# Layer 0 attention: unpadded keys, each head's scores as a 64-row matmul into its own bank, copies by ScalarE alone

## The chip, the cores and the metric

The kernel runs on one core of one Trainium2 chip. The metric is device time in microseconds (us), from launch to end; three runs are shown for the kernel before. A core has five engines that run side by side and wait for each other through semaphores: TensorE (PE; its weight loads are listed apart as PEld), VectorE (DVE), ScalarE (ACT), GpSimd (POOL) and SyncE (SP), which issues the DMAs. Matmul results land in PSUM, a memory of eight banks of 512 fp32 columns, from which VectorE and ScalarE copy them on to SBUF.

## The reference

Two transformer layers over 8 sequences of 256 rows, 512 wide. Layer 0 is causal attention with 32 query heads and 8 key heads of 16 dimensions, followed by a layer norm, a feed-forward with a routed low-rank part, and another layer norm. Layer 1 is attention with heads of 128 dimensions and a wide feed-forward; it is not touched here. What is changed computes these lines, per sequence:

```python
xq = apply_rotary_emb((x @ Wq).reshape(b, s, 32, 16))
xk = apply_rotary_emb((x @ Wk).reshape(b, s, 8, 16))        # each key head serves 4 query heads
scores = jnp.einsum('bqhd,bkhd->bhqk', xq, xk) / math.sqrt(16)
scores = jnp.where(causal, scores, -jnp.inf)
probs = jax.nn.softmax(scores, axis=-1)
out = jnp.einsum('bhqk,bkhd->bqhd', probs, xv)
```

## The kernel before

Layer 0 (`layer0`) handles the 8 sequences as 8 batches, numbered 0 to 7, and within a batch the 32 heads as 16 pairs, numbered 0 to 15. Two heads that share a key head make a pair (`i`), two pairs a key head (`g = i // 2`). Every engine has its own program with the same skeleton: a `prologue`, `batch(b, heads, tails)` for each batch, an `epilogue`. In a batch the attention of batch `b` runs pair by pair, and between the pairs stand pieces of two other batches: the projections, rotations and transposes of batch `b + 1` ("heads") and the output projection, norms and feed-forward of batch `b - 1` ("tails"). The order of the pieces is written out by hand with `if i == ...`, for each engine apart. Batches 0 and 1 are written out, batches 2 to 6 are one hardware loop on TensorE and VectorE (2 to 5 on ScalarE), batch 7 is written out again. So TensorE and VectorE jump back at the starts of batches 3, 4, 5 and 6.

Precision: queries and keys are split in a high and a low part. A head's 16 dimensions become 64 rows (high and low of the query against high and low of the key), so two heads fill 128 rows of `QT`, 64 each. `KZ` holds each key head twice with zeros: in columns 0 to 255 rows 0 to 63 hold the keys and the rest is zero, in columns 256 to 511 it is the other way round. One matmul over 128 rows thus yields the scores of both heads side by side.

One pair goes through these steps; the lines are those of the profile:

- `scores` (TensorE, L301 and L302): queries 128 to 255 against all 256 keys, both heads in one 512-column matmul into PSUM bank `2 * st`; queries 0 to 127 against keys 0 to 127 in one of 256 columns into bank `2 * st + 1` (`st = i % 2`). The scores of pair `i + 2` are issued while pair `i` is being finished, and wait until both banks are free, that is until both copies of `turned(i)` are done (`pT0_done`, `pT1_done`).
- `mask_scores` (VectorE, L828 and four times L835): mask, negate and take the minimum of each row.
- `exponentials` (ScalarE, four times L622).
- `turn` (TensorE, L309, L310, L313): six 128x128 transposes of the weights into the same two banks, four into the first, two into the second, with a semaphore step after each bank.
- `turned`: ScalarE copies the first bank, 512 columns (L629), and VectorE the second, 256 columns (L842), to `pT`. On ScalarE `turned(i)` stands ahead of `exponentials(i + 1)`; on VectorE it stands behind `mask_scores(i + 1)`.
- `weigh` (TensorE, L327 and L330): weights times values, in matmuls of 32 output partitions at different places of the array; fp32, two passes each.

`keys_turned` brings the transposed keys from PSUM into `KZ`: ScalarE copies rows 0 to 63 (L612, `kz_top`), VectorE then rows 64 to 127 (L820, `kz_bottom`), four times a batch. The `pool.memset` of L1182 zeroes `KZ` once. Other lines that the prediction names: L24 to L26 are the three products of a split matmul (`product`), L407 is the transpose of the routing weights in pair 11, for which VectorE's `sparsemax` of pair 10 (L908 to L924) is needed, L634 ScalarE's copy of the weighted values.

Of the kernel before, what the change touches and what calls it, by code (L numbers as in the profile page):

```python
# [5 lines left out]
F32 = mybir.dt.float32  # L6
# [26 lines left out]
def layer0(nc, xT_in, x_in_t, w_qkv, w_o, w_base, w_lr, w_lb, b_base_row, b_router_row, cos_t, sin_t, mask_t, ident_t,  # L33
# [9 lines left out]
    with ExitStack() as ctx:  # L43
# [6 lines left out]
        def pair(name, shape):  # L50
# [17 lines left out]
        KZ = sb("KZ", [P, G, 2, S], F32R)  # L68
# [3 lines left out]
        pT = sb("pT", [P, 2, 6 * P])  # L72
# [21 lines left out]
        qt_done, kz_top, kz_bottom, v_set, s_done, masked = (  # L94
            sem("qt_done"), sem("kz_top"), sem("kz_bottom"), sem("v_set"), sem("s_done"), sem("masked"))
        exp_done, p_turned, pT0_done, pT1_done, pv_done, ot_done = (
            sem("exp_done"), sem("p_turned"), sem("pT0_done"), sem("pT1_done"), sem("pv_done"), sem("ot_done"))
# [116 lines left out]
        def _(pe):  # L214
# [16 lines left out]
            def keys_values(n, t):  # L231

                if t == 0:
                    wait(pe, kz_top, 4 * n)
                    wait(pe, kz_bottom, 4 * n)
# [6 lines left out]
            def turn_queries(n, k, t):  # L242

                wait(pe, q_lo, 2 * n + 1 + t)
                if (k, t) == (0, 0):
                    wait(pe, added, 4 * n - 7)
                    wait(pe, kz_top, 4 * n - 1)
                    wait(pe, kz_bottom, 4 * n - 1)
# [6 lines left out]
                elif (k, t) == (2, 1):  # L255
                    wait(pe, added, 4 * n - 4)
                    wait(pe, kz_top, 4 * n + 2)
                    wait(pe, kz_bottom, 4 * n + 2)
# [13 lines left out]
            def turn_keys(n, k, t):  # L272
# [4 lines left out]
                elif (k, t) == (0, 1):  # L277
                    wait(pe, x1_hi, 2 * n - 3)
                    wait(pe, kz_top, 4 * n + 1)
                    wait(pe, kz_bottom, 4 * n + 1)  # L280
# [10 lines left out]
            def scores(n, i):  # L291

                N, st, g = NP * n + i, i % 2, i // 2
                if i % 4 == 0:
                    wait(pe, qt_done, 8 * n + QI[i // 4, 1] + 1)
                if i % 8 == 0:
                    wait(pe, kz_top, 4 * n + 2 * (i // 8) + 2)
                    wait(pe, kz_bottom, 4 * n + 2 * (i // 8) + 2)
                wait(pe, pT0_done, N - 1)
                wait(pe, pT1_done, N - 1)  # L300
                pe.matmul(bank[:, 2 * st, :], QT[:, i, P:S], KZ[:, g], start=True, stop=True)  # L301
                pe.matmul(bank[:, 2 * st + 1, 0:S], QT[:, i, 0:P], KZ[:, g, :, 0:P], start=True, stop=True).then_inc(s_done, 1)  # L302

            def turn(n, i):
# [3 lines left out]
                for h in range(2):  # L308
                    pe.transpose(bank[:, 2 * st, h * S:h * S + P], p[:, st, h, 2 * P:3 * P], ident[:])  # L309
                    mm = pe.transpose(bank[:, 2 * st, h * S + P:(h + 1) * S], p[:, st, h, 0:P], ident[:])  # L310
                mm.then_inc(p_turned, 1)
                for h in range(2):
                    mm = pe.transpose(bank[:, 2 * st + 1, h * P:(h + 1) * P], p[:, st, h, P:2 * P], ident[:])  # L313
                mm.then_inc(p_turned, 1)

            def weigh(n, i):

                N, st, g = NP * n + i, i % 2, i // 2
                wait(pe, pT0_done, N + 1)
                wait(pe, pT1_done, N + 1)  # L320
# [4 lines left out]
                for h in range(2):  # L325
                    j = 2 * (i % 2) + h
                    pe.matmul(bank[VC * j:VC * (j + 1), OB, 0:S], V[:, 0, g], pT[:, st, h * S:(h + 1) * S], start=True, stop=False)  # L327
                for h in range(2):
                    j = 2 * (i % 2) + h
                    mm = pe.matmul(bank[VC * j:VC * (j + 1), OB, P:S], V[:, 1, g], pT[:, st, 4 * P + h * P:4 * P + (h + 1) * P],  # L330
# [10 lines left out]
            def turn_outputs(m, t):  # L341

                wait(pe, o_out, G * m + G)
                if t == 0:
                    wait(pe, x2_lo, 2 * m)
                    wait(pe, kz_top, 4 * m + 7, 4 * B)
                    wait(pe, kz_bottom, 4 * m + 7, 4 * B)
# [21 lines left out]
            def turn_x1(m, t):  # L369

                wait(pe, normed, 4 * m + 1 + t)
                if t == 0:
                    wait(pe, kz_top, 4 * m + 9, 4 * B)
                    wait(pe, kz_bottom, 4 * m + 9, 4 * B)
# [15 lines left out]
            def base(m, t, part):  # L390
# [4 lines left out]
                if part == 0:  # L395
                    if t == 0:
                        wait(pe, q_parts, 2 * m + 6, 2 * B)
                    wait(pe, kz_top, 4 * m + (8, 10)[t], 4 * B)
                    wait(pe, kz_bottom, 4 * m + (8, 10)[t], 4 * B)
# [183 lines left out]
        def _(act):  # L583
# [1552 lines left out]
```

## Time and profile before

| what | us |
|---|---|
| device time, three runs | 2332.35 median (2330.53 to 2336.29) |
| span of the profiled execution | 2333.2 |
| of it, layer 0 up to its last attention pair | about 605 |
| TensorE busy over the span | 2210.4 (95%) |
| VectorE busy | 1603.0 (69%) |
| ScalarE busy | 1072.6 (46%) |

The span runs from the first to the last instruction of the program. The page gives no other time of that execution; the span lies 0.9 us above the median of the runs. A busy TensorE means that an instruction is in its pipeline, not that it runs at its peak. Up to about 605 us TensorE is busy 528.96 of 605 us, with a mean granted clock of 0.94; from there to the end 1681.47 of 1728.20 us, with 0.99. VectorE and ScalarE are busier in layer 0 (405.50 and 376.03 of 605 us) than their shares of the whole span say.

### The profile page before, as it was taken

How to read it: one execution, taken by the hardware profiler on the slowest of the kernel's cores; microseconds unless marked ns; L12 is line 12 of the kernel's file. 1: busy time of each engine (PE TensorE's matmuls, PEld its weight loads, DVE VectorE, ACT ScalarE, POOL GpSimd, SP SyncE). 2: the span in 40 equal slices, each digit the busy share in tenths (PEclk: the TensorE clock that was granted, in tenths of full speed). 3: DMA queues.
4: the chain of work that ended last, by engine and by line, in shares of the span. 5: the costliest groups of instructions: out<-in, count | busy, mean ns of one | idle time of the engine just before them, and what ended most of it. 6: DMA issues, size and time to landing. Idle time of an engine off the chain costs nothing. (4 is left out here: it accounts for less than half of the span.)

```text
span 2333.2 us, 45098 instructions
## 1 busy us (share of the span) xinstructions
PE 2210.4 (95%) x14400; PEld 1921.7 (82%) x14400; DVE 1603.0 (69%) x4994; ACT 1072.6 (46%) x2782; POOL 795.9 (34%) x621
## 2 busy tenths in 40 slices
PE   6899888988779999999999999999999999899998
PEld 4677666766579999999999999999999997788886
DVE  5577666767567777777777777777778886433336
ACT  3766656666334444444444444444444444222222
POOL 2444323431133443443443434434434333211011
PEclk8999989999889999999999999999999999999999
DMA  2100111012160000000000100000000000000001
GB/s 86 55 29 19 46 46 46 0 37 73 45 275 0 18 28 0 18 27 0 18 27 0 45 0 18 27 0 18 27 0 18 0 0 28 19 27 19 26 18 72
DMA packets 19868, 73.34 MB, mean 31 GB/s; under 512 B 2624, under 2 KB 3136, under 8 KB 17600
## 3 DMA queue, kind: packets, MB, share of 16 engines
q1 hardware_dynamic: 19776, 72.36, 8.8%
q8 instruction: 27, 0.44, 0.1%
q14 instruction: 65, 0.53, 0.1%
HBM read 55.57 MB, written 16.78 MB: 31 GB/s over the span
## 5 line engine op out<-in xcount | busy, mean ns | idle before, releaser
L1468 ACT ACTIVATE a_q_hi<-kept_rows 128x512 fp32r<-128x512 f32 x128 | 81.3, 635 | 403.2 <-POOL kept_rows L1270 401.1
L1455 ACT ACTIVATE kept_rows<-kept_rows,a_nmax 128x128 f32<-128x128 f32 (+1 forms) x512 | 227.0, 445 | 65.2 <-DVE a_nmax L1542 63.7
L26 PE MATMUL a_bank<-a_XT_hi,a_Wq_lo 128*128 (+1 forms) x896 | 253.6, 283 | 0.0
L24 PE MATMUL a_bank<-a_XT_hi,a_Wq_hi 128*128 (+1 forms) x896 | 253.6, 283 | 0.0
L25 PE MATMUL a_bank<-a_XT_lo,a_Wq_hi 128*128 (+1 forms) x896 | 253.6, 283 | 0.0
L1270 POOL TENSOR_TENSOR kept_rows<-kept_rows,a_tmp 128x512 f32<-128x512 f32 x127 | 164.5, 1295 | 191.4 <-DVE a_tmp L1562 191.4
L24 PE MATMUL a_bank<-a_Wo_hi,a_o_hi 128*128 128x512 f32 x512 | 205.5, 401 | 1.1 <-DVE a_o_lo L1520 1.1
L1668 POOL TENSOR_TENSOR a_k<-a_k,a_tmp 128x256 f32<-128x256 f32 x64 | 47.2, 738 | 452.2 <-DVE a_tmp L1562 452.2
L622 ACT ACTIVATE l_p<-l_p,l_nmax 128x256 f32<-128x256 f32 (+1 forms) x512 | 190.2, 447 | 22.9 <-DVE l_nmax L835 22.9
L26 PE MATMUL a_bank<-a_Wo_hi,a_o_lo 128*128 128x512 f32 x512 | 199.8, 390 | 0.0
L25 PE MATMUL a_bank<-a_Wo_lo,a_o_hi 128*128 128x512 f32 x512 | 199.5, 390 | 0.0
L1272 POOL TENSOR_TENSOR a_q_lo<-kept_rows,a_q_hi 128x512 fp32r<-128x512 f32 x127 | 164.8, 1297 | 94.6 <-ACT a_q_hi L1468 94.6
L835 DVE CUSTOM_DVE_ANT_0 l_p<-l_bank,kept_mask 128x256 f32<-128x256 f32 (+1 forms) x512 | 151.9, 353 | 38.6 <-issue 37.4
L1553 DVE TENSOR_SCALAR kept_rows<-kept_rows,a_rinv 128x128 f32<-128x128 f32 (+1 forms) x512 | 169.4, 389 | 4.5
L24 PEld LDWEIGHTS a_bank<-a_XT_hi,a_Wq_hi 128*128 128x128 f32 x896 | 172.0, 192 | 0.0
L25 PEld LDWEIGHTS a_bank<-a_XT_lo,a_Wq_hi 128*128 128x128 f32 x896 | 172.0, 192 | 0.0
L26 PEld LDWEIGHTS a_bank<-a_XT_hi,a_Wq_lo 128*128 128x128 f32 x896 | 172.0, 192 | 0.0
L1956 DVE TENSOR_TENSOR f_h_lo<-f_h,f_h_hi 128x512 fp32r<-128x512 f32 x64 | 47.2, 778 | 175.5 <-ACT f_h_hi L1875 175.3
L1520 DVE TENSOR_TENSOR a_o_lo<-a_bank,a_o_hi 128x512 fp32r<-128x512 f32 x128 | 88.2, 690 | 93.8 <-ACT a_o_hi L1443 83.0
L1542 DVE CUSTOM_DVE_ANT_0 kept_rows<-a_bank,kept_mask 128x128 f32<-128x128 f32 (+1 forms) x512 | 151.2, 351 | 0.6 <-PE a_bank L26 0.6
L1583 DVE TENSOR_TENSOR a_pT_lo<-a_bank,a_pT_hi 128x512 fp32r<-128x512 f32 x192 | 120.6, 683 | 26.8 <-ACT a_pT_hi L1475 26.8
L1561 DVE TENSOR_TENSOR a_tmp<-a_bank,kept_sin 64x512 f32<-64x512 f32 (+1 forms) x192 | 116.0, 604 | 2.6
(271 smaller groups left out, 6719.6 us busy)
## 6 DMA issues: line engine op xcount, KB each, us to landing
kept_stage<-w_attn SPq DMA_DIRECT2D x7, 1536.0 KB, 6.0
kept_stage<-w_attn SPq DMA_DIRECT2D x8, 1024.0 KB, 4.8
kept_raw<-w_ffn SPq DMA_DIRECT2D x8, 513.0 KB, 3.4
kept_rows<-xT SPq DMA_DIRECT2D x8, 512.0 KB, 5.7
l_X<-x SPq DMA_DIRECT2D x8, 512.0 KB, 4.0
x<-l_X SPq DMA_DIRECT2D x16, 256.0 KB, 2.0
x2T_hi<-kept_stage SPq DMA_DIRECT2D x8, 512.0 KB, 4.0
x2T_lo<-kept_stage SPq DMA_DIRECT2D x8, 512.0 KB, 5.2
```

The costliest lines, as they stand in the source:

```text
L24: pe.matmul(out, w[0], x[0], start=first, stop=False)
L25: pe.matmul(out, w[0], x[1], start=False, stop=False)
L26: return pe.matmul(out, w[1], x[0], start=False, stop=last)
L622: act.activation(t, t, ACT.Exp, bias=nmax[:, st, j:j + 1], scale=-1.0).then_inc(exp_done, 1)
L835: dve.tensor_tensor_reduce(t, src, msk, -SCALE, BIG, ALU.add, ALU.min, nmax[:, st, j:j + 1]).then_inc(masked, 1)
L1270: eng.tensor_tensor(q32[:, hs, :], q32[:, hs, :], tmp[:, hs, :], ALU.add).then_inc(q_rot, 1)
L1272: eng.tensor_tensor(q[1][:, hs, :], q32[:, hs, :], q[0][:, hs, :].bitcast(F32), ALU.subtract).then_inc(q_lo, 1)
L1455: act.activation(t, t, ACT.Exp, bias=nmax[:, j:j + 1], scale=-1.0, accum_out=rsum[:, j:j + 1]).then_inc(exp_done, 1)
L1542: dve.tensor_tensor_reduce(t, src, msk, -SCALE, BIG, ALU.add, ALU.min, nmax[:, j:j + 1]).then_inc(masked, 1)
L1553: dve.tensor_scalar(t, t, rinv[:, half * HG + h:half * HG + h + 1], None, ALU.mult).then_inc(p_ready, 1)
L1561: dve.tensor_tensor(tmp_t[0:64], src[64:128], s_lo, ALU.mult)
L1583: dve.tensor_tensor(pT[1][:, c], bank[:, S0 + i, :], pT[0][:, c].bitcast(F32), ALU.subtract).then_inc(pT_lo, 1)
```

## The change

- `KZ`, with its zeros, becomes `KT2`, half the size: rows 0 to 63 and rows 64 to 127 both hold the keys, in the same columns. The `memset` of `KZ` goes.
- `scores` becomes four matmuls over 64 rows: the first head uses rows 0 to 63, the second rows 64 to 127, and each writes into a bank of its own, 256 columns and then 128 columns behind them. In the built program they carry the tile size 64x128 at the row positions 0 and 64; all other matmuls keep theirs (128x128, and 128x32 in `weigh`).
- `turn` follows that layout: three transposes to each bank, and one semaphore step at the end.
- `turned` is done by ScalarE alone, 768 columns from two banks in one instruction; the copy on VectorE goes, and so does its semaphore.
- `keys_turned` is done by ScalarE alone, all 128 rows in one instruction; the copy on VectorE goes. One semaphore, `k_set`, takes the place of `kz_top` and `kz_bottom`.

```diff
-        KZ = sb("KZ", [P, G, 2, S], F32R)
+        KT2 = sb("KT2", [P, G, S], F32R)
...
-                wait(pe, pT0_done, N - 1)
-                wait(pe, pT1_done, N - 1)
-                pe.matmul(bank[:, 2 * st, :], QT[:, i, P:S], KZ[:, g], start=True, stop=True)
-                pe.matmul(bank[:, 2 * st + 1, 0:S], QT[:, i, 0:P], KZ[:, g, :, 0:P], start=True, stop=True).then_inc(s_done, 1)
+                wait(pe, pT_done, N - 1)
+                for h in range(2):
+                    rows_h = slice(64 * h, 64 * h + 64)
+                    pe.matmul(bank[:, 2 * st + h, 0:S], QT[rows_h, i, P:S], KT2[rows_h, g], start=True, stop=True)
+                for h in range(2):
+                    rows_h = slice(64 * h, 64 * h + 64)
+                    mm = pe.matmul(bank[:, 2 * st + h, S:S + P], QT[rows_h, i, 0:P], KT2[rows_h, g, 0:P], start=True, stop=True)
+                mm.then_inc(s_done, 1)
...
                 for h in range(2):
-                    pe.transpose(bank[:, 2 * st, h * S:h * S + P], p[:, st, h, 2 * P:3 * P], ident[:])
-                    mm = pe.transpose(bank[:, 2 * st, h * S + P:(h + 1) * S], p[:, st, h, 0:P], ident[:])
+                    pe.transpose(bank[:, 2 * st + h, 0:P], p[:, st, h, 2 * P:3 * P], ident[:])
+                    pe.transpose(bank[:, 2 * st + h, P:S], p[:, st, h, 0:P], ident[:])
+                for h in range(2):
+                    mm = pe.transpose(bank[:, 2 * st + h, S:S + P], p[:, st, h, P:2 * P], ident[:])
                 mm.then_inc(p_turned, 1)
-                for h in range(2):
-                    mm = pe.transpose(bank[:, 2 * st + 1, h * P:(h + 1) * P], p[:, st, h, P:2 * P], ident[:])
-                mm.then_inc(p_turned, 1)
...
-                act.activation(KZ[0:64, 4 * k:4 * k + 4, 0, tok(t)], bank[0:64, KB[k, t], :].rearrange("p (j t) -> p j t", j=4),
-                               ACT.Copy).then_inc(kz_top, 1)
+                act.activation(KT2[:, 4 * k:4 * k + 4, tok(t)], bank[:, KB[k, t], :].rearrange("p (j t) -> p j t", j=4),
+                               ACT.Copy).then_inc(k_set, 1)
...
-                wait(act, p_turned, 2 * N + 1)
+                wait(act, p_turned, N + 1)
                 wait(act, pv_done, N - 1)
-                act.activation(pT[:, st, 0:4 * P], bank[:, 2 * st, :], ACT.Copy).then_inc(pT0_done, 1)
+                act.activation(pT[:, st], bank[:, 2 * st:2 * st + 2, 0:3 * P], ACT.Copy).then_inc(pT_done, 1)
...
-            def turned(n, i):
-
-                N, st = NP * n + i, i % 2
-                wait(dve, p_turned, 2 * N + 2)
-                wait(dve, pv_done, N - 1)
-                dve.tensor_scalar(pT[:, st, 4 * P:6 * P], bank[:, 2 * st + 1, 0:S], 1.0, None, ALU.mult).then_inc(pT1_done, 1)
...
-            pool.memset(KZ[:].bitcast(F32), 0.0).then_inc(zeroed, 1)
```

Three places show how the instructions stand. On TensorE, in pair 11 of the looped batches, before; `l_hw` are the routing weights, `l_p` the softmax weights:

```order
L407 MATMUL l_bank<-kept_ident,l_hw 128x128
L301 MATMUL l_bank<-l_KZ,l_QT 128x512 [waits l0_pT1_done,l0_pT0_done]
L302 MATMUL l_bank<-l_KZ,l_QT 128x256
L327 MATMUL l_bank<-l_pT,l_V 32x256 [waits l0_pT1_done,l0_pT0_done]
L327 MATMUL l_bank<-l_pT,l_V 32x256
L330 MATMUL l_bank<-l_pT,l_V 32x128 x2
L309 MATMUL l_bank<-kept_ident,l_p 128x128 [waits l0_exp_done]
```

The same place in the changed kernel (line numbers shift with the code):

```order
L401 MATMUL l_bank<-kept_ident,l_hw 128x128
L297 MATMUL l_bank<-l_KT,l_QT 128x256 [waits l0_pT_done]
L297 MATMUL l_bank<-l_KT,l_QT 128x256
L300 MATMUL l_bank<-l_KT,l_QT 128x128 x2
L324 MATMUL l_bank<-l_pT,l_V 32x256 [waits l0_pT_done]
L324 MATMUL l_bank<-l_pT,l_V 32x256
L327 MATMUL l_bank<-l_pT,l_V 32x128 x2
L308 MATMUL l_bank<-kept_ident,l_p 128x128 [waits l0_exp_done]
```

Nothing changes its place on TensorE: two score matmuls become four, and the wait for two copies becomes the wait for one.

On VectorE, from the routing logits of pair 9 to the start of `sparsemax` in pair 10, before (the four masking steps between are L835; the last of them stands here):

```order
L894 TENSOR_TENSOR l_z<-l_bank,l_b_router 128x16 [waits l0_lr_done]
L820 CAST l_KZ<-l_bank 64x4x128 [waits l0_s_done,l0_kz_top,l0_k_turned]
L828 MEMSET l_gate 128x1 [waits l0_gate_passed,l0_s_done]
L835 ISA l_p,l_nmax<-l_bank,kept_mask 128x128
L842 TENSOR_SCALAR l_pT<-l_bank 128x256 [waits l0_pv_done,l0_p_turned]
L850 RECIPROCAL l_rinv<-l_bank 128x8 [waits l0_o_out,l0_oT_turned,l0_o_turned]
L852 TENSOR_TENSOR l_Oat<-l_bank,l_rinv 128x2x64 [waits l0_rinv_done]
L908 MEMSET l_gate 128x1 [waits l0_routing_steps]
```

And now:

```order
L874 TENSOR_TENSOR l_z<-l_bank,l_b_router 128x16 [waits l0_lr_done]
L815 MEMSET l_gate 128x1 [waits l0_gate_passed,l0_s_done]
L822 ISA l_p,l_nmax<-l_bank,kept_mask 128x128
L830 RECIPROCAL l_rinv<-l_bank 128x8 [waits l0_o_out,l0_oT_turned,l0_o_turned]
L832 TENSOR_TENSOR l_Oat<-l_bank,l_rinv 128x2x64 [waits l0_rinv_done]
L888 MEMSET l_gate 128x1 [waits l0_routing_steps]
```

The two copies L820 and L842 are gone from VectorE, and nothing else moved.

On ScalarE, pair 13 before:

```order
L607 ACTIVATE l_QT<-l_bank 128x4x128 [waits l0_s_done,l0_q_turned]
L629 ACTIVATE l_pT<-l_bank 128x512 [waits l0_pv_done,l0_p_turned]
L622 ACTIVATE l_p<-l_p,l_nmax 128x256 [waits l0_masked]
L622 ACTIVATE l_p<-l_p,l_nmax 128x128 [waits l0_masked]
L634 ACTIVATE l_ot<-l_bank 128x256 [waits l0_o_turned,l0_pv_done]
```

And now:

```order
L601 ACTIVATE l_QT<-l_bank 128x4x128 [waits l0_s_done,l0_q_turned]
L623 ACTIVATE l_pT<-l_bank 128x768 [waits l0_pv_done,l0_p_turned]
L616 ACTIVATE l_p<-l_p,l_nmax 128x256 [waits l0_masked]
L616 ACTIVATE l_p<-l_p,l_nmax 128x128 [waits l0_masked]
L628 ACTIVATE l_ot<-l_bank 128x256 [waits l0_o_turned,l0_pv_done]
```

The order is the same; the copy ahead of the exponentials of the next pair has 768 columns in place of 512.

## Rows read from the trace of the kernel before

**Rows 1.** The page's first line:

```profile
span 2333.2 us, 45098 instructions
```

**Rows 2.** Waits up to 605 us: who for whom, total us, times, longest:

```profile
PE l_bank L301 <- DVE l_pT L842: 36.7, 31, 5.9
```

**Rows 3.** Groups by line, up to 605 us: count, busy us, mean ns, idle before:

```profile
L634 ACT ACTIVATE l_ot<-l_bank 128x256 f32<-128x256 f32 x64 | 24.6, 385 | 55.4 <-PE l_bank L330 50.1 <-issue 5.2
```

**Rows 4.** Timeline, batch 2, pairs 11 and 12: start us, us, idle before in brackets:

```profile
220.74 1.49 ACT L622 ACTIVATE l_p<-l_p,l_nmax 128x256 f32<-128x256 f32 x4 [1.91 <-DVE l_nmax L835]
221.39 0.42 DVE L842 TENSOR_SCALAR l_pT<-l_bank 128x256 f32<-128x256 f32 x1
221.96 0.49 PE L301 MATMUL l_bank<-l_KZ,l_QT 128*128 128x512 f32 x1 [1.25 <-DVE l_pT L842]
...
224.02 0.48 PE L309 MATMUL l_bank<-kept_ident,l_p 128*128 128x128 f32 x1
```

**Rows 5.** Timeline, batch 5, start of pair 12:

```profile
457.28 0.33 PE L309 MATMUL l_bank<-kept_ident,l_p 128*128 128x128 f32 x1
```

**Rows 6.** Pairs 11 and 12 of batches 2, 5: us, busy by engine, PEclk, DMA:

```profile
217.54:230.04 12.50, 10.80 (x61) 7.64 (x59) 8.36 (x40) 6.26 (x14) 3.05 (x2) 0.86 0.00 1
451.59:462.54 10.95, 9.28 (x61) 6.69 (x59) 8.35 (x40) 6.26 (x14) 3.09 (x2) 1.00 0.00 1
```

**Rows 7.** Timeline, start of batch 3, pair 0 to the start of pair 1:

```profile
248.26 0.06 DVE L828 MEMSET l_gate<- 128x1 f32 x1 [7.86 <-issue]
...
248.76 1.49 ACT L622 ACTIVATE l_p<-l_p,l_nmax 128x256 f32<-128x256 f32 x4 [2.71 <-DVE l_nmax L835]
...
253.23 0.42 PE L309 MATMUL l_bank<-kept_ident,l_p 128*128 128x128 f32 x1
```

**Rows 8.** Timeline, start of batch 5, pair 0:

```profile
404.79 0.59 ACT L629 ACTIVATE l_pT<-l_bank 128x512 f32<-128x512 f32 x1
...
406.89 0.77 PE L301 MATMUL l_bank<-l_KZ,l_QT 128*128 128x512 f32 x1 [5.17 <-DVE l_pT L842]
```

**Rows 9.** Timeline, batch 2, pair 13 to the start of pair 14:

```profile
230.73 0.60 ACT L629 ACTIVATE l_pT<-l_bank 128x512 f32<-128x512 f32 x1 [0.76 <-PE l_bank L310]
...
231.22 1.48 ACT L622 ACTIVATE l_p<-l_p,l_nmax 128x256 f32<-128x256 f32 x4
231.52 0.47 PE L301 MATMUL l_bank<-l_KZ,l_QT 128*128 128x512 f32 x1 [0.31 <-DVE l_pT L842]
...
232.81 0.33 PE L309 MATMUL l_bank<-kept_ident,l_p 128*128 128x128 f32 x1
```

**Rows 10.** Timeline, batch 2, pair 8 to the start of pair 9:

```profile
205.76 1.48 ACT L622 ACTIVATE l_p<-l_p,l_nmax 128x256 f32<-128x256 f32 x4
...
208.20 0.33 PE L309 MATMUL l_bank<-kept_ident,l_p 128*128 128x128 f32 x1
```

**Rows 11.** Timeline of TensorE, batch 5, pairs 9 and 10, full clock:

```profile
445.15 0.48 PE L301 MATMUL l_bank<-l_KZ,l_QT 128*128 128x512 f32 x1
445.48 0.28 PE L302 MATMUL l_bank<-l_KZ,l_QT 128*128 128x256 f32 x1
445.68 0.63 PE L327 MATMUL l_bank<-l_pT,l_V 128*32 128x256 f32 x4
446.14 0.39 PE L330 MATMUL l_bank<-l_pT,l_V 128*32 128x128 f32 x4
...
446.62 0.27 PE L310 MATMUL l_bank<-kept_ident,l_p 128*128 128x128 f32 x1
446.73 0.27 PE L309 MATMUL l_bank<-kept_ident,l_p 128*128 128x128 f32 x1
...
448.96 0.40 PE L301 MATMUL l_bank<-l_KZ,l_QT 128*128 128x512 f32 x1
449.20 0.28 PE L302 MATMUL l_bank<-l_KZ,l_QT 128*128 128x256 f32 x1
449.32 0.40 PE L24 MATMUL l_bank<-l_Wb_hi,l_x1T_hi 128*128 128x512 f32 x1
```

More of the change, by code:

```diff
@@ L233, in keys_values @@
                 if t == 0:
-                    wait(pe, kz_top, 4 * n)
-                    wait(pe, kz_bottom, 4 * n)
+                    wait(pe, k_set, 4 * n)
                 for kt in range(KT):
@@ L246, in turn_queries @@
                     wait(pe, added, 4 * n - 7)
-                    wait(pe, kz_top, 4 * n - 1)
-                    wait(pe, kz_bottom, 4 * n - 1)
+                    wait(pe, k_set, 4 * n - 1)
                 elif (k, t) == (1, 0):
@@ L256, in turn_queries @@
                     wait(pe, added, 4 * n - 4)
-                    wait(pe, kz_top, 4 * n + 2)
-                    wait(pe, kz_bottom, 4 * n + 2)
+                    wait(pe, k_set, 4 * n + 2)
                 elif (k, t) == (3, 0):
@@ L278, in turn_keys @@
                     wait(pe, x1_hi, 2 * n - 3)
-                    wait(pe, kz_top, 4 * n + 1)
-                    wait(pe, kz_bottom, 4 * n + 1)
+                    wait(pe, k_set, 4 * n + 1)
                 elif (k, t) == (1, 0):
@@ L318, in weigh @@
                 N, st, g = NP * n + i, i % 2, i // 2
-                wait(pe, pT0_done, N + 1)
-                wait(pe, pT1_done, N + 1)
+                wait(pe, pT_done, N + 1)
                 if i == 0:
@@ L372, in turn_x1 @@
                 if t == 0:
-                    wait(pe, kz_top, 4 * m + 9, 4 * B)
-                    wait(pe, kz_bottom, 4 * m + 9, 4 * B)
+                    wait(pe, k_set, 4 * m + 9, 4 * B)
                 else:
@@ L814, in rotate_keys @@
                 mm.then_inc(k_parts, 1)
-            def keys_turned(n, k, t):
-                wait(dve, k_turned, 4 * n + 2 * k + t + 1)
-                wait(dve, kz_top, 4 * n + 2 * k + t + 1)
-                wait(dve, s_done, NP * n - NP + 8 * k + 8 if not (isinstance(n, int) and n == 0) else 0)
-                dve.tensor_copy(KZ[64:128, 4 * k:4 * k + 4, 1, tok(t)], bank[64:128, KB[k, t], :].rearrange("p (j t) -> p j t", j=4))\
-                    .then_inc(kz_bottom, 1)
             def mask_scores(n, i):
@@ L949, in batch @@
                         mask_scores(n, i + 1 - NP)
-                    turned(b, i)
                     if i == 8:
@@ L1068, in _ @@
             wait(dve, dve_zeroed, 1)
-            wait(dve, zeroed, 3)
+            wait(dve, zeroed, 2)
             wait(dve, consts_in, 16 * 3)
@@ L1180, in epilogue @@
                 rescale(m, 1, 1)
-            pool.memset(KZ[:].bitcast(F32), 0.0).then_inc(zeroed, 1)
             pool.memset(V[:], 0.0).then_inc(zeroed, 1)
             pool.memset(mhalf[:], -0.5).then_inc(zeroed, 1)
+            wait(pool, zeroed, 2)
+            pool.memset(V[:, :, :, HD:HD + 1], 1.0).then_inc(zeroed, 1)
             wait(pool, zeroed, 3)
-            pool.memset(V[:, :, :, HD:HD + 1], 1.0).then_inc(zeroed, 1)
-            wait(pool, zeroed, 4)
             prologue(0)
```

36 lines of the change are left out of this document (12 added, 24 removed).

## The prediction

> **What bounds the kernel now.** I went from the page to the waits, then into the timeline of the places that the waits name. The change touches layer 0 only, the first 605 of 2333.2 us [rows 1]; what it saves there should carry through, since the later layers start from what layer 0 finishes. The list of waits puts one wait on top for TensorE: scores that wait for VectorE's copy of the turned weights, 31 times, 36.7 us in all [rows 2]. That copy does the smaller share of the work, 256 of 768 columns, but it stands in VectorE's queue behind the masking of the next pair, so it is late wherever VectorE was held up by something else. The timeline shows two such places in each batch. In pair 11 TensorE sits idle for 1.25 us before scores, until the copy L842 is done [rows 4]: VectorE comes from the long sparsemax. At the jump back of the loop VectorE stands still for 7.86 us for which the profile shows no releaser ("issue") [rows 7], and scores wait 5.17 us in a row of the same kind [rows 8]. In the other pairs TensorE mostly runs through: in pair 8 the exponentials of pair 9 end at 205.76 + 1.48 = 207.24, and TensorE comes to turn them at 208.20, 0.96 us later [rows 10]. There a faster VectorE gains nothing and a slower ScalarE costs nothing, as long as it is slower by less than 0.96.
>
> **The change part by part.** The sum is made against the span, 2333.2, which lies 0.9 above the median of the runs.
>
> First, pairs 11 and 12 of batches 1 to 6. With VectorE's copy gone, scores of pair 11 no longer wait. The next late thing is the exponentials of pair 12, which end at 220.74 + 1.49 = 222.23 [rows 4]; TensorE starts to turn 0.11 after such an end (231.22 + 1.48 = 232.70, start 232.81 [rows 9]). They come earlier too: sparsemax and the masking ahead of them stand behind the copy of pair 10 on VectorE, 0.42 [rows 4]. (The key copy there goes as well, but the division L850 in between waits for a transpose, so I count only the 0.42.) New start of pair 12: 222.23 - 0.42 + 0.11 = 221.92 in place of 224.02, a gain of 2.10. And pairs 11 and 12 took 12.50 us at a mean granted clock of 0.86 in batch 2, but 10.95 at 1.00 in batch 5 [rows 6]: after the idle time the clock was at its lower level, 1.2 GHz in place of 2.4, for a while. Batches 1 to 4 show this, 5 and 6 don't. At full clock pair 12 takes 462.54 - 457.28 = 5.26 [rows 5, 6], against 230.04 - 224.02 = 6.02; with less idle time I expect 5.26 everywhere, another 0.76. So a batch with the low clock gains 2.86 and comes to 9.64; the two without come to the same 9.64 and gain 1.31. Together 4 x 2.86 + 2 x 1.31 = 14.1. If the clock still drops, it is 4 x 2.10 + 2.6 = 11.0.
>
> Second, the jumps back, four of them. VectorE's 7.86 stay. Scores of pair 2 then wait for ScalarE's copy, and the next late thing is the exponentials of pair 1, which need VectorE's masking after the jump: 248.76 + 1.49 + 0.11 = 250.36 in place of 253.23 [rows 7]. VectorE reaches the jump 0.43 later (the copy of pair 15 delays ScalarE's part of the x2 split by that; the next paragraph has the 0.43), so 2.87 - 0.43 = 2.44 are gained. In batch 5 ScalarE itself is late: its copy ends at 405.38, then at 405.38 + 0.43 + 0.21 = 406.02, scores start 0.15 behind that, 406.17 in place of 406.89 [rows 8]: 0.72. Batch 6 is like batch 3, batch 4 between the two (1.6). Sum 7.2; without the delay it would be about 9, and it is nothing if the reload grows by as much.
>
> Third, ScalarE's longer copy. 256 columns take 385 ns [rows 3], 512 take 0.60 us [rows 9]: 0.21 more for 256 more, so 768 take about 0.81. It also starts two transposes later, 2 x 0.11 [rows 11]. So the copy ends 0.43 later, and with it the exponentials behind it in ScalarE's queue. This costs nothing where TensorE is late by 0.96, and all of it where TensorE waits: scores of pair 13 start 0.19 after ScalarE's copy (VectorE's ends about then too), and pair 14 starts 0.11 after its exponentials [rows 9]. Pairs 13 and 14 of a batch are of this kind: 0.43 and, where ScalarE is late anyway, 0.21 more; pair 15 waits for VectorE's copy like pair 11 and gives back some 0.26 (an estimate). That is 0.38 x 6 batches = 2.3. In batch 0 nothing fills the gaps, and I count eight pairs with such a wait: 8 x 0.43 = 3.4. Batch 7 has waits of both kinds, about zero.
>
> Fourth, the score matmuls. The trace has no matmul over 64 rows; the nearest are weigh's, 32 columns of the array wide. Their four passes of 256 columns take 446.14 - 445.68 = 0.46 [rows 11]. A plain fp32 pass of 128 columns takes 0.11 (446.62 to 446.73), so four of 256 one after another would take 0.88: they run two at a time. I take it that two halves of rows do the same. But changing the shape costs: scores' second matmul is followed after 0.12 by one of its own shape (449.20 to 449.32), after 0.20 by weigh (445.48 to 445.68), so a change costs 0.08; and where scores' weights were not loaded ahead, the first matmul takes 0.33 instead of 0.24, so a load in the open costs 0.09. Now: change 0.08, load 0.09, 256 columns 0.12, 128 columns 0.06, change 0.08, in all 0.43. Before: 0.33 + 0.20 = 0.53 with the open load, 0.24 + 0.20 = 0.44 without. I count 4 pairs a batch of the first kind that don't wait, 24 x 0.10 = 2.4 gained; the others gain nothing.
> The Trainium skill, "TensorEngine Tiling (Array Packing)", Key Properties, says that changing the tiling mode drains the engine while different tiles load and multiply in parallel. By its drain this change, which adds a third change of mode to each pair, would be a loss; by its parallel tiles a gain; the rows above price both, and they nearly cancel.
>
> Bounds of that: if the change into the 64-row shape were free, another 0.08 x 72 pairs (12 in each of six batches run without a wait) = 6 are gained. If the 128-column matmuls ran in two passes of 0.11 like weigh's, 0.16 x 72 = 12 are lost. The first rival holds the other end.
>
> Key copies: ScalarE's has as many columns as before, so I count nothing; VectorE's went from under TensorE's cover. The memset ran in the first microseconds while TensorE waited for data: nothing.
>
> Sum: 2333.2 - 14.1 - 7.2 + 2.3 + 3.4 - 2.4 = 2315.2, say 2315.
>
> **The rivals.** (a) The two halves run one after the other. Then 0.18 of streaming and one more open load, 0.09, come to each of 72 pairs: 0.27 x 72 = 19 lost in place of 2.4 gained, 2315.2 + 2.4 + 19 = 2337; with the loads overlapped, 0.18 x 72 = 13 and 2331. I take 2334, which is no change. For it: the trace has no row of this shape. Against it: weigh's pairs.
> (b) Slower: the copy on ScalarE alone becomes what every pair waits for. Place: L629's successor ahead of the next exponentials. Price 0.43 a pair. It decides once the 0.96 of slack in pairs like 8 is used up, say because ScalarE's other copies fall behind too. If it did so in all 96 pairs of batches 1 to 6, of which 12 are counted above: 2315.2 + 0.43 x 84 + the 7.2 of the jumps = 2359. Against it: 0.43 is under half of that slack.
> The Trainium skill, the same page, PSUM Bottleneck, advises to use both ScalarE and VectorE to empty PSUM; by that rule this change goes the wrong way, and the time is that of this rival. The trace bears it out for pairs 13 and 14 only.
> (c) The change does what it says, but the waits only move: the clock still falls in pairs 11 and 12 (14.1 becomes 11.0), and the jump back takes all of its 7.2 again: 2315.2 + 3.1 + 7.2 = 2325.5.
>
> **How the numbers follow.** The forecast has 0.60, (a) 0.21, (b) 0.08, (c) 0.11. The forecast's own range is 2304 (6 from a free change of shape, 5 from jumps and clock) to 2326. The range to hold the time 8 times in 10 takes in (c) and (a) and leaves out (b) and the tails: 2304 to 2336. A measurement of this kernel tells about 0.3%, 7 us, from no change; faster means under 2325, slower over 2339. Faster: 0.60 x 0.95 + 0.11 x 0.45 + 0.21 x 0.05 = 0.63. Slower: 0.08 + 0.21 x 0.35 + 0.01 = 0.16. Same: 0.21.
>
> **What would show it.** In the profile after: the wait of scores for VectorE is gone; in pair 11 no idle time before scores, pairs 11 and 12 together 9.6 us with the clock at 1.00; at the jumps TensorE waits before pair 1's transposes, not before scores, for about 2.4 us less in all in batches 3 and 6; ScalarE's copy takes 0.81; pair 13 is 0.43 longer. The two 64-row matmuls of a kind start within 0.02 of each other; a start 0.12 apart is rival (a). If the copy's line shows up as the releaser of most scores, it is (b). I am wrong if the gain lies elsewhere than in pairs 11, 12 and the jumps, or if layer 1 starts as late as before.

## The result and the profile after

The changed kernel takes 2304.49 us (median of 4 runs, 2301.06 to 2306.32) against 2333.36 (2330.53 to 2336.29): a ratio of 0.988, interval 0.9866 to 0.9894. 29 us are gained where 18 were forecast; the time lies 0.5 us above the low end of the range, 2304. The profiled execution, the shortest of the four, went from 2333.2 [rows 1] to this, on the page's first line:

```profile
span 2299.3 us, 44939 instructions
```

Of the 33.9 us, 32.6 are gained by the start of layer 0's last pair (602.4 before, 569.8 after). The table gives the time from one batch's first transpose of softmax weights to the next batch's, which compares the kernels stage by stage; the last column runs from batch 7's first to the last pair's.

| us | 0 | 1 | 2 | 3 | 4 | 5 | 6 | 7 |
|---|---|---|---|---|---|---|---|---|
| before | 60.64 | 67.96 | 68.21 | 78.70 | 78.57 | 75.24 | 74.62 | 55.88 |
| after | 59.02 | 66.14 | 67.13 | 69.45 | 71.53 | 69.61 | 67.12 | 58.27 |

The gain sits in batches 3 to 6, those that begin with a jump back, and by pairs it comes in two pieces:

| us (pair 0 of each batch; then pairs 11 and 12 together) | 1 | 2 | 3 | 4 | 5 | 6 |
|---|---|---|---|---|---|---|
| pair 0, before | 4.72 | 4.81 | 13.81 | 13.74 | 13.39 | 12.41 |
| pair 0, after | 4.75 | 5.58 | 7.85 | 8.38 | 8.03 | 5.61 |
| 11 + 12, before | 12.55 | 12.50 | 12.50 | 12.50 | 10.94 | 11.05 |
| 11 + 12, after | 9.76 | 9.82 | 9.77 | 9.76 | 9.77 | 9.83 |

**Pairs 11 and 12** give 13.3 us. The window of [rows 6] for batch 2 (us, then busy time by engine, granted clock, DMA), and pair 11 in TensorE's timeline (start, us, idle before):

```profile
214.53:224.34 9.81, 9.30 (x64) 6.56 (x62) 7.47 (x37) 6.47 (x14) 2.94 (x2) 1.00 0.00 1
```

```profile
214.53 0.33 PE L308 MATMUL l_bank<-kept_ident,l_p 128*128 128x128 f32 x1
...
217.25 0.39 PE L297 MATMUL l_bank<-l_KT,l_QT 64*128 64x256 f32 x2
...
218.90 0.33 PE L308 MATMUL l_bank<-kept_ident,l_p 128*128 128x128 f32 x1 [0.44 <-ACT l_p L616]
```

Scores (L297, L301 before) no longer show idle time for a copy, where [rows 4] have 1.25; the next late thing is the exponentials, as the prediction said, and they cost 0.44. The clock stays at its upper level (1.00, where it was 0.86).

**The jumps back** give 23.5 us in pair 0 of batches 3 to 6. Batch 3 after, beside [rows 7]:

```profile
234.26 1.29 DVE L867 TENSOR_TENSOR kept_stage<-l_bank,kept_stage 128x512 fp32r<-128x512 f32 x2 [2.24 <-ACT kept_stage L634]
235.47 0.42 DVE L822 CUSTOM_DVE_ANT_0 l_p<-l_bank,kept_mask 128x256 f32<-128x256 f32 x1
235.50 0.06 DVE L815 MEMSET l_gate<- 128x1 f32 x1
...
236.11 0.38 ACT L628 ACTIVATE l_ot<-l_bank 128x256 f32<-128x256 f32 x1 [0.91 <-issue]
238.13 0.42 ACT L596 ACTIVATE l_V<-l_v 128x256 f32<-128x256 f32 x1 [1.64 <-issue]
```

L867 is the last instruction of VectorE's loop, L815 and L822 its first: masking follows without a gap, where the kernel before stood still for 7.86 ("issue", no releaser). ScalarE, which jumps back at batches 3, 4 and 5, still has two such gaps, 0.91 and 1.64. Where VectorE's went, the list of DMA queues has a hint: the instructions come by DMA, in transfers of about 8 KB (0.53 MB in 65). Queue 14 over the whole span, before, after:

```profile
q14 instruction: 65, 0.53, 0.1%
```

```profile
q14 instruction: 43, 0.35, 0.1%
```

TensorE's largest waits after, up to 600 us (total, times, longest), beside [rows 2]:

```profile
PE l_bank L297 <- ACT l_pT L623: 18.8, 25, 1.9
PE l_bank L308 <- ACT l_p L616: 7.9, 28, 1.8
```

### The profile page after: what moved, and what is told of

Its sections match the earlier page's. It is cut to its first block and busy times, and to the rows that moved or that the text cites. A ratio compares the mean times of both kernels' runs of the same rounds, so it can differ in the third digit from the quotient of the medians.

```text
span 2299.3 us, 44939 instructions
## 1 busy us (share of the span) xinstructions
PE 2194.2 (95%) x14656; PEld 1908.8 (83%) x14656; DVE 1536.6 (67%) x4834; ACT 1098.8 (48%) x2782; POOL 791.8 (34%) x620
## 5 line engine op out<-in xcount | busy, mean ns | idle before, releaser
L822 DVE CUSTOM_DVE_ANT_0 l_p<-l_bank,kept_mask 128x256 f32<-128x256 f32 (+1 forms) x512 | 151.4, 353 | 99.0 <-issue 99.0
L623 ACT ACTIVATE l_pT<-l_bank 128x768 f32<-128x768 f32 x128 | 104.1, 813 | 81.2 <-PE l_bank L311 80.6
```

The costliest lines, as they stand in the source:

```text
L623: act.activation(pT[:, st], bank[:, 2 * st:2 * st + 2, 0:3 * P], ACT.Copy).then_inc(pT_done, 1)
L822: dve.tensor_tensor_reduce(t, src, msk, -SCALE, BIG, ALU.add, ALU.min, nmax[:, st, j:j + 1]).then_inc(masked, 1)
```

## The experiments

The theories on the jumps were three. A place is the number of an instruction in its engine's program. S: the standstill went because VectorE's loop got shorter (363 instructions before, 302 after, counted in the built program). P: because the loop lies at other places of VectorE's program (574 to 936 before, 492 to 793 after; 82 instructions ahead of it went too). T: because VectorE no longer copies. They are told apart with waits for a semaphore that was set long ago: they do nothing but take up places, two waits to an instruction.

**1. The loop as long as before, at its new place.** In VectorE's `batch`, at the end of each pair:

```diff
+                    if not isinstance(b, int) and i < 15:
+                        for _ in range(10 if i == 4 else 8):
+                            wait(dve, consts_in, 16 * 3)
```

> The changed kernel with 61 instructions more in VectorE's loop (122 waits for a semaphore that was set long ago, two to an instruction), spread over pairs 0 to 14 of the looped batches; the loop has 363 instructions again, as in the kernel before, and begins where the changed kernel's begins. Theory S (VectorE's standstill of 7.4 us at each jump back went because the loop became shorter): the standstill is back, 7 us or more at batches 3, 4, 5 and 6, pair 0 of each goes from 7.5 to 11 us or more, and the time rises by 14 to 25 us against the changed kernel, to 2318 to 2330. Theory P (it went because the loop begins at another place of the program): no standstill, 2305 plus at most 4 for the waits. Theory T (it went because VectorE no longer copies the turned weights, whatever its program's length): no standstill, the same 2305 to 2309.

Measured: 2315.55 us, ratio 0.9933 (0.9913 to 0.9953). There is a standstill, but of 3.0 to 3.5 us at batches 3 to 5:

```profile
240.08 0.06 DVE L815 MEMSET l_gate<- 128x1 f32 x1 [3.02 <-issue]
311.11 0.06 DVE L815 MEMSET l_gate<- 128x1 f32 x1 [3.51 <-issue]
```

No theory had that: T falls, S gets half of its standstill.

**2. The short loop at the old place.** In VectorE's program, ahead of the first batch:

```diff
             prologue(0)
+            for _ in range(164):
+                wait(dve, consts_in, 16 * 3)
             wait(dve, tables_in, 16 * 5)
```

> The changed kernel with 82 instructions more on VectorE ahead of layer 0's first batch (164 waits already met, in a stretch where VectorE is idle for 6 us), so that its loop of 302 instructions begins as many instructions into the program as the loop of the kernel before. Theory S: no standstill at the jumps, within 3 us of the changed kernel. Theory P: the standstill of about 7 us is back at batches 3 to 6, and the time rises by 14 to 25 us, to 2318 to 2330. Theory T: as S.

Measured: 2327.49 us, ratio 0.9982 (0.9973 to 0.9992). The standstill is back, 302 instructions or not. Batch 3, the gap, pair 0 as a window, and queue 14 over the span:

```profile
246.38 0.06 DVE L815 MEMSET l_gate<- 128x1 f32 x1 [7.69 <-issue]
```

```profile
236.94:250.55 13.61, 6.53 (x41) 4.48 (x40) 4.09 (x22) 5.37 (x12) 0.00 (x0) 0.83 0.46 158
```

```profile
q14 instruction: 64, 0.52, 0.1%
```

So the place decides: where the loop begins and, by run 1, where it ends. At the old place the whole change is worth some 0.2%: most of its gain came with the 82 instructions that it removed ahead of the loop.

**3. Score matmuls over 128 rows.**

```diff
-                    rows_h = slice(64 * h, 64 * h + 64)
+                    rows_h = slice(0, P)
```

> The changed kernel with its four score matmuls of each pair over all 128 rows instead of 64 (so the two heads' scores are added to each other, which the reference does not do; all else is the same). They keep the array's whole shape and run one after the other. If the halves side by side are worth their streaming (0.22 to 0.27 us a pair less, by rows of the trace of before), scores to weigh goes from 0.38 to about 0.5 us, and about 72 pairs in layer 0 cost 0.1 to 0.15 each: 7 to 11 us more. If the change of shape eats it, as the rows of pairs 9 and 10 say, the time stays within 3 us. If a change of shape costs more than that, it falls by 5 us or more.

Measured: 2305.97 us, ratio 0.9887 (0.987 to 0.9903), the time of the changed kernel. The groups of the first score line (count, busy, mean ns), changed kernel and this one:

```profile
L297 PE MATMUL l_bank<-l_KT,l_QT 64*128 64x256 f32 x256 | 49.6, 384 | 19.1 <-ACT l_pT L623 18.8
```

```profile
L297 PE MATMUL l_bank<-l_KT,l_QT 128*128 128x256 f32 x256 | 58.3, 309 | 19.4 <-ACT l_pT L623 19.4
```

A 64-row matmul lasts longer by itself, 384 ns, but two of them take 0.39 together in the timeline (203.10 is the start of the second kind):

```profile
202.88 0.39 PE L297 MATMUL l_bank<-l_KT,l_QT 64*128 64x256 f32 x2
203.10 0.22 PE L300 MATMUL l_bank<-l_KT,l_QT 64*128 64x128 f32 x2
203.26 0.62 PE L324 MATMUL l_bank<-l_pT,l_V 128*32 128x256 f32 x4
```

```profile
205.80 0.50 PE L297 MATMUL l_bank<-l_KT,l_QT 128*128 128x256 f32 x2
206.14 0.34 PE L300 MATMUL l_bank<-l_KT,l_QT 128*128 128x128 f32 x2
206.41 0.63 PE L324 MATMUL l_bank<-l_pT,l_V 128*32 128x256 f32 x4
```

The halves run at the same time: scores to weigh is 0.38 against 0.61. About half of that goes into the change of shape ahead of scores (in pair 7, 0.39 from the matmuls ahead to scores against 0.29). What is left is 4.00 against 4.12 us in pair 7, and the batches without a standstill (1, 2) are longer by 0.41 and 0.26 here. Too little for the whole time to show.

**4. The copy by two engines again** (384 columns each, VectorE's behind its masking as before):

```diff
-                act.activation(pT[:, st], bank[:, 2 * st:2 * st + 2, 0:3 * P], ACT.Copy).then_inc(pT_done, 1)
+                act.activation(pT[:, st, 0], bank[:, 2 * st, 0:3 * P], ACT.Copy).then_inc(pT_done, 1)
...
+                dve.tensor_scalar(pT[:, st, 1], bank[:, 2 * st + 1, 0:3 * P], 1.0, None, ALU.mult).then_inc(pT1_done, 1)
```

> The changed kernel with the second bank of the turned weights (384 of the 768 columns) copied by VectorE again, behind its masking, as the kernel before did with 256. VectorE's loop has 334 instructions. If what pairs 11 and 12 gained comes from ScalarE copying alone, pairs 11 and 12 go back from 9.8 to between 11 and 12.5 us, 6 times 1.2 to 2.7 us, with scores waiting for VectorE; pairs 13 to 15 and 8 and 9 give 0.4 us each back. At the jumps: theory T has 5 to 6 us more in pair 0 of batches 3 to 6 in any case; theories S and P only if VectorE's standstill is back, which shows as idle time without a releaser ahead of the masking. Sum without the standstill 2308 to 2318, with it 2325 to 2340.

Measured: 2317.71 us, ratio 0.9939 (0.9923 to 0.9956). TensorE's first wait is the old one:

```profile
PE l_bank L299 <- DVE l_pT L832: 24.6, 31, 3.0
```

Pairs 11 and 12 take 10.95 instead of 9.82 in batch 2. But pairs 8 and 9 take 7.98 instead of 8.30, pair 0 of batch 2 4.75 instead of 5.58, pair 13 2.83 instead of 3.15 and batch 7 56.01 instead of 58.27; pair 15 is the other way round, 3.70 instead of 3.15. So ScalarE alone wins pairs 11, 12 and 15 and loses several others. Batch 2 as a whole is 67.28 against 67.13. The standstill, now 3.4 to 3.7 us, makes the difference of the two times:

```profile
239.32 0.06 DVE L818 MEMSET l_gate<- 128x1 f32 x1 [3.44 <-issue]
```

**5. The kernel before, moved.** Run 2's edit in the kernel before, with 100 waits.

> The kernel before, with 50 instructions more on VectorE ahead of layer 0's first batch (100 waits already met, in a stretch where VectorE is idle for 6 us); its loop of 363 instructions begins 624 instructions into the program instead of 574. So far the standstill was 7.5 to 7.9 us for a loop over places 574 to 936 of the program, 7.2 to 7.7 for 574 to 875, 3.4 to 3.7 for 554 to 887, 3.0 to 3.5 for 492 to 854, and none for 492 to 793. Theory B (the program comes in blocks of equal length; the jump is free where the loop lies in two neighbouring blocks; a boundary lies a few places behind 574 and the next ones every 256): 624 to 986 lies in two blocks, the standstill goes, pair 0 of batches 3 to 6 falls from 13 to 8 or 9 us, and the time falls by 14 to 22 us, to 2311 to 2319, without any part of the change. Rival S (the length decides alone): the standstill stays at 7.5, the time at 2331 to 2335. The Trainium skill, Runtime: NRT & Kernel Launch, Instruction fetch mechanics, says that the instruction memory holds two lines of 256 instructions each and that a taken branch to a target outside of them has to wait for a fetch; theory B is that rule.

Measured: 2314.74 us, ratio 0.9934 (0.9918 to 0.9951): over half of the change's gain with no part of it. But the standstill is shortened, not gone:

```profile
242.08 0.06 DVE L828 MEMSET l_gate<- 128x1 f32 x1 [2.38 <-issue]
317.46 0.06 DVE L828 MEMSET l_gate<- 128x1 f32 x1 [3.33 <-issue]
```

The time was as expected and the reason not quite: blocks of 256 don't fit.

**6. ScalarE's loop moved by 40, in the changed kernel.** Ahead of ScalarE's prologue:

```diff
+            for _ in range(80):
+                wait(act, consts_in, 16 * 3)
             prologue(0)
```

> The changed kernel with 40 instructions more on ScalarE ahead of its prologue (80 waits already met, in a stretch where ScalarE is idle for 5 us); its loop of 262 instructions begins at place 356 instead of 316. In the changed kernel ScalarE stands still for 0.9 us ahead of its first and for 1.6 to 2.2 us ahead of its second instruction of batches 3, 4 and 5. Theory B, if ScalarE's boundaries lie where VectorE's do: a boundary lies a few places behind 318, the loop's first instructions stand in front of it and the rest behind; moved by 40, the loop begins well inside a block, both standstills go, pair 0 of batches 3, 4 and 5 falls from 7.9 to 8.4 us to 5.6 to 6.0, and the time falls by 6 to 9 us below the changed kernel, to 2295 to 2299. Rival: ScalarE's standstill belongs to every jump, or to the transfers of the other engines at that time: it stays, and the time is 2304 to 2306.

Measured: 2293.44 us, ratio 0.9848 (0.9832 to 0.9865), a little better than expected. Pair 0 is 5.57 to 5.62 us in batches 3 to 6, and no "issue" is left on ScalarE there.

**7. ScalarE's loop written out.**

```diff
-            with act.Fori(2, B - 2) as b:
+            for b in range(2, B - 2):
                 batch(b, True, True)
```

> The changed kernel with ScalarE's batches 2 to 5 written out, without its loop in layer 0. Theory B: without a jump there is no standstill of ScalarE at batches 3 to 5; pair 0 there is 5.6 to 6.0 us, and the time 2295 to 2299, as with the moved loop. Rival (code without a jump is fetched no earlier, and the transfers of the other engines hold it up): standstills of 1 to 2 us stay somewhere in each batch, and the time is within 3 us of the changed kernel or above it.

Measured: 2293.06 us, ratio 0.9852 (0.9834 to 0.987): the same as run 6. Code without a jump has no standstill here.

**8. VectorE's loop moved further.** Run 2's edit and 100 waits more, ahead of VectorE's first wait for data.

> The changed kernel with 132 instructions more on VectorE ahead of layer 0's first batch (82 where they stood in the run with the moved loop, and 50 ahead of the first work that needs data), so that its loop of 302 instructions lies at places 624 to 925. Moved by 82 it stood still for 7.2 to 7.7 us. Theory B: 624 to 925 lies in two neighbouring blocks, the standstill is gone again, and from batch 2 to batch 7 the lengths are those of the changed kernel (67 to 71.5 us); the time is 2305 plus at most 6 for the waits in the prologue. Rival (the further back the loop, the longer the jump takes; or any added instruction ahead disturbs it): a standstill of 7 us or more, 2325 or above.

Measured: 2304.18 us, ratio 0.9894 (0.9874 to 0.9913). Moved by 82 it stands still, by 132 it doesn't: no gap ahead of L815 in any batch. What counts is neither the distance nor the added instructions, but the place. VectorE's first instruction in batch 3:

```profile
237.06 0.06 DVE L815 MEMSET l_gate<- 128x1 f32 x1
```

**9. The kernel before with both loops moved a little.** 24 waits on VectorE and 12 on ScalarE, at the places of runs 2 and 6.

> The kernel before, with 12 instructions more on VectorE (24 waits already met) and 6 more on ScalarE (12 waits) ahead of layer 0's first batch; VectorE's loop lies at places 586 to 948 of its program, ScalarE's at 322 to 583. The last run of this kind left 2.4 to 3.5 us of VectorE's standstill at 624 to 986, so blocks of 256 don't fit. Theory C, from the nine places so far: blocks of 128 instructions (the transfers of 8192 bytes that the trace shows), with boundaries at 576, 704, 832, 960 on VectorE and 320, 448, 576 on ScalarE; the jump back is free where the loop's last block is at most the second behind its first, costs one reload of about 3.4 us otherwise, and two in a row where the loop begins just ahead of a boundary. Then both loops are free here, no standstill on either engine, each batch from 3 to 6 is as long as batch 2 (68.2 us), and the time falls by 4 x 7 to 4 x 10 us less the change of clock, to 2293 to 2303: the kernel before is within 10 us of the changed kernel at its best place, and the change itself is worth that difference. Rival (moving by 12 is too little, since a reload depends on the length alone with 363 instructions): 2.4 to 3.5 us a jump stay on VectorE, and the time is 2304 to 2314.

Measured: 2295.82 us, ratio 0.9845 (0.9828 to 0.9862). Eighteen instructions that do nothing bring more than the change did. Pair 0 of batch 3 (13.81 before), and queue 14 over the span (65 before):

```profile
238.72:243.50 4.78, 4.78 (x38) 3.80 (x37) 4.62 (x23) 4.14 (x11) 0.00 (x0) 1.00 0.87 286
```

```profile
q14 instruction: 30, 0.25, 0.0%
```

TensorE is busy for all of its 4.78 us. Pairs 11 and 12 are as they were, with the wait for VectorE and the low clock:

```profile
216.81:229.33 12.52, 10.86 (x61) 7.74 (x59) 8.36 (x40) 6.26 (x14) 3.06 (x2) 0.86 0.00 0
```

The four runs of this kernel lie at 2291.5, 2292.6, 2299.1 and 2300.3, with mean clocks of 0.983, 0.983, 0.979 and 0.979; the profiled one is the last. Whether pairs 11 and 12 kept the full clock in the two short ones has no trace.

**10 and 11. ScalarE's loop moved by 6, and by 2, in the changed kernel.** Run 6's edit with 12 and with 4 waits.

> The changed kernel with 6 instructions more on ScalarE ahead of its prologue; its loop lies at 322 to 583 in place of 316 to 577. Theory C: its first block is now the one behind the boundary at 320, ScalarE's standstills at batches 3 to 5 go as they did at 356, and the time is 2291 to 2295. Rival (the 40 instructions worked by their distance or by the delay in the prologue): 2301 to 2306.

> The changed kernel with 2 instructions more on ScalarE ahead of its prologue; its loop lies at 318 to 579. Theory C: it still begins ahead of the boundary at 320, and its last block is the third behind the first; the standstills of 0.9 and 1.6 to 2.2 us stay at batches 3 to 5, and the time is that of the changed kernel, 2301 to 2306. Rival (any shift helps): 2291 to 2295.

Measured: by 6, 2294.32 us, ratio 0.9848 (0.9832 to 0.9864); by 2, 2309.06, ratio 0.9907 (0.989 to 0.9923). Four instructions apart, batch 3 on ScalarE, by 6 and by 2:

```profile
234.60 0.60 ACT L601 ACTIVATE l_QT<-l_bank 128x512 fp32r<-128x512 f32 x1
235.07 0.39 ACT L628 ACTIVATE l_ot<-l_bank 128x256 f32<-128x256 f32 x1
235.34 0.43 ACT L596 ACTIVATE l_V<-l_v 128x256 f32<-128x256 f32 x1
```

```profile
236.89 0.60 ACT L601 ACTIVATE l_QT<-l_bank 128x512 fp32r<-128x512 f32 x1
241.10 0.38 ACT L628 ACTIVATE l_ot<-l_bank 128x256 f32<-128x256 f32 x1 [3.61 <-issue]
241.38 0.41 ACT L596 ACTIVATE l_V<-l_v 128x256 f32<-128x256 f32 x1
```

By 2 it is 3 us above what was expected: one gap of 3.0 to 3.6 in place of two of 0.9 and 1.6 to 2.2.

**12. VectorE's help in four pairs.** Run 4's split for pairs 0, 9, 13 and 14 alone, and run 10's waits.

```diff
+                if i in SHARED:            # (0, 9, 13, 14)
+                    act.activation(pT[:, st, 0], bank[:, 2 * st, 0:3 * P], ACT.Copy).then_inc(pT_done, 1)
+                else:
```

> The changed kernel with ScalarE's loop at 322 and with VectorE copying the second bank of the turned weights (384 columns) in pairs 0, 9, 13 and 14 alone, where the run with two engines was 0.83, 0.95, 0.32 and 0.04 us shorter in batch 2 (its pair 8 0.63 longer); in pairs 11, 12 and 15, where it was longer, ScalarE copies alone. VectorE's loop lies at 507 to 816, within three blocks of theory C. Expected: pair 0 5.6 to 4.8, pairs 8 and 9 8.3 to 8.0, pair 13 3.15 to 2.83, together 1.4 us in each of eight batches; the time 2278 to 2287. Rival (the pairs' gains don't add, since ScalarE's lateness is carried on from pair to pair): within 4 us of the changed kernel with its loop moved, 2289 to 2296.

Measured: 2289.16 us, ratio 0.9828 (0.9812 to 0.9845), the best of all, 15 us under the changed kernel; but 10 of them are run 10's, and the interval overlaps with that one's. Pairs 13 and 14 gained 0.32 and 0.04; pairs 0 and 9 stayed at about 5.6 and 5.1. So in run 4 it was not their own copy that made them shorter; there pairs 15 and 8, longer by 0.55 and 0.63, came ahead of them; that this is the reason is argued, not shown by a run. The rival was right.

## Why the prediction was right and wrong

**Right: pairs 11 and 12.** 14.1 us forecast, 13.3 measured; 9.64 a batch forecast, 9.8 measured, at full clock in all six batches. Run 4 shows the wait to be a cause: with VectorE's copy back the two pairs take 10.95 us, at a clock of 1.00 in all six batches. So the wait is worth 1.1 us a batch, and the low clock another 1.55 (12.50 against 10.95 [rows 6]); the forecast had 2.10 and 0.76, so its sum was nearly right and its split was not. What makes the clock fall stays open: with the same wait the kernel before keeps the full clock in two batches, run 5 in four, and run 9 in none (12.5 us).

**Wrong: "VectorE's 7.86 stay".** This is the step that failed. I took the standstill for a property of the jump, priced only what stands behind it, 7.2 us, and put nothing on the chance that it goes; pair 0 of batches 3 to 6 gained 23.5, and pair 1 another 1.7. Two things in reach spoke against me. The same jump costs ScalarE two gaps of 1.7 and 2.0 where VectorE has 7.86 (rows below, batch 3 before), so its price isn't fixed. And the change takes 82 instructions from ahead of VectorE's loop and 61 from inside it, which I had only looked at for what they do. Runs 1, 2, 5, 8 and 9 show the cause: where the loop begins and ends in the program. What the prediction should have had is a rival "the jump gets free or dearer, because the loop moves": 4 x 6 to 7 us either way.

```profile
241.76 0.38 ACT L634 ACTIVATE l_ot<-l_bank 128x256 f32<-128x256 f32 x1 [1.71 <-issue]
244.19 0.42 ACT L602 ACTIVATE l_V<-l_v 128x256 f32<-128x256 f32 x1 [2.04 <-issue]
```

That the time still lies within the range is luck. The low end allowed for a free change of shape and for 5 us from the jumps and the clock; pairs 0 and 1 alone beat the jumps' 7.2 by 18. The gain did lie where the prediction looked for it, in pairs 11, 12 and at the jumps, but at the jumps not by what it named.

**Wrong in size, each a few us.** Batch 0: 3.4 lost forecast, 1.6 gained, most of it in pair 9, 6.25 to 4.64; there ScalarE waits for a weight, whose transfer landed at 78.91 before and at 76.29 after. The traces point to the change: SyncE issues that transfer when GpSimd has finished the weight before it, and GpSimd's work up to there begins when VectorE has rotated the queries, at 56.61 before and at 54.00 after. Where VectorE copies in every pair (before, runs 4, 5 and 9) pair 9 takes 5.4 to 6.3 us, in all other runs 4.2 to 5.0. Pairs 13 to 15: 2.3 forecast, 0.5 measured, since each takes 3.15 now, in pair 15 less than before. Score matmuls: 2.4 gained forecast, about nothing measured; run 3 shows the 0.1 a pair that they save over whole rows. Not in the sum at all: pairs 8 and 9, 7.83 to 8.30, 2.8 us in six batches. The slack of 0.96 that I read in pair 8 [rows 10] is that of the exponentials alone; behind them ScalarE has four copies of x1 (L634 of the changed kernel, L640 before), one of which TensorE needs in pair 9. They come later by the longer copy, and TensorE now waits for them, 4.5 us in eight batches, where it was 0.2 in all:

```profile
PE l_bank L382 <- ACT l_x1T L634: 4.5, 8, 1.2
```

And batch 7, "about zero", lost 2.4: 0.8 in pair 0, 0.9 in pair 9, and 1.0 in six pairs in which ScalarE is waited for, 3.15 us each; the rest nearly cancels.

**The rivals.** (a) The halves one after the other: refuted by run 3's rows, 0.39 for two of 384 ns. The Trainium skill, "TensorEngine Tiling (Array Packing)", Key Properties, has tiles running in parallel and a drain at a change of mode; both agree with the trace: the two halves take 0.39 together, and the change ahead of them costs 0.10. Against the kernel before they nearly cancel (pair 7 of batch 2: 4.04 before, 4.00 after). (b) ScalarE's copy as every pair's wait: 25 times, 18.8 us in all, so in part; pairs 13 to 15 and batch 7 are of its kind. (c) Waits that only move: refuted, the clock stayed up in pairs 11 and 12.

**What the change itself is worth.** At the best places tried the kernel before has 2295.82 and the changed one 2294.32 (run 6: 2293.44), medians of four runs each with ratios of 0.9845 and 0.9848: no difference that can be measured. In the profiled executions it is 2298.5 against 2289.2, since there the one's clock still falls in pairs 11 and 12. Of 29 us, some 23 came from where VectorE's loop happened to come to lie (2327.49 in run 2 against 2304.49).

## What to carry to other kernels

Where a change adds or removes instructions on an engine with a hardware loop, count how many stand ahead of the loop and in it, and compare two kernels only with their loops at equally good places. A standstill without a releaser at each jump back is worth an experiment with a few waits that are already met. And an engine's copy that is late in one place of a batch may be a reason to move that copy and not all sixteen; no run tried that by itself, and run 12, which comes nearest, is 5 us better than run 10 with intervals that overlap.

## What the runs showed of the hardware

I had not expected that a jump back is free, or costs 3 or 7 us, by its place. Loops of layer 0 on these two engines (places counted in the built program; gap ahead of the loop's first instructions):

| kernel | engine | places | gap, us |
|---|---|---|---|
| after | VectorE | 492 to 793 | none |
| run 12 | VectorE | 507 to 816 | none |
| run 9 | VectorE | 586 to 948 | none |
| run 8 | VectorE | 624 to 925 | none |
| run 1 | VectorE | 492 to 854 | 3.0 to 3.5 |
| run 4 | VectorE | 554 to 887 | 3.4 to 3.7 |
| run 5 | VectorE | 624 to 986 | 2.4 to 3.5 |
| run 2 | VectorE | 574 to 875 | 5.6 to 7.7 |
| before | VectorE | 574 to 936 | 6.5 to 7.9 |
| runs 6, 10 | ScalarE | 356 to 617, 322 to 583 | none |
| after | ScalarE | 316 to 577 | 0.9, then 1.6 to 2.2 |
| before | ScalarE | 316 to 577 | 1.7 to 1.8, then 2.0 to 4.6 |
| run 11 | ScalarE | 318 to 579 | 3.0 to 3.6 |

Runs 1 to 5 and 8 have ScalarE's loop at 316 too, with gaps of 0.9 to 1.9, then 1.6 to 4.8; why they differ at one place stays open.

As to which loops have a gap, all of them fit one rule: blocks of 128 instructions, with boundaries at 448, 576, 704, 832 and 960 on VectorE and at 320, 448 and 576 on ScalarE; the jump is free where the loop ends in the third block or earlier, counted from that in which it begins, and costs one reload otherwise; two in a row where it begins a few places ahead of a boundary (574; ScalarE's two gaps at 316, but not at 318). Of all equal block lengths up to 600, the nine rows of VectorE leave 74 and 75 and those from 121 to 137; with ScalarE's four places 121 to 129 are left. The rule was stated ahead of runs 9 to 12; it got right which loops have gaps, though not the size in run 11. What the memory holds at a jump no trace shows, so the rule in places stays one that fits.

That instructions are fetched at the jumps with a gap the transfers do show. Each is 8.2 KB (0.53 MB in 65). Over the span queue 14 has 64 or 65 in the five kernels whose VectorE loop has a gap (before, runs 1, 2, 4 and 5), 43 to 45 where only ScalarE's has one (after, runs 3, 8 and 11), and 28 to 31 where neither has (runs 6, 7, 9, 10 and 12). In runs 9, 10 and 12 none comes between 240 and 480 us, over three jumps of VectorE and two of ScalarE. These counts don't tell long gaps from short ones, but the times do. In batch 6, where only VectorE jumps, its work starts again 1.4 to 1.7 us after the second transfer has landed in runs 1, 4 and 5, with gaps of 3.2 to 3.5; in run 2 and the kernel before, with 5.6 and 6.5, it starts again about 1.5 us after the third. There the long gap is one transfer more.

The Trainium skill, "Runtime: NRT & Kernel Launch", Instruction fetch mechanics, says that an engine's instruction memory is refilled in blocks as the program runs on, and that a taken branch to a target outside of what it holds waits for a fetch. The gaps agree with that. Its figures, blocks of 256 instructions of which two are held, differ from what these two engines show: by them a loop that lies in two neighbouring blocks has no gap, and then runs 1 and 5 cannot both have one, wherever the boundaries are. There the runs decide.
